# Query preparations: who issues the stores of the query parts, and where the first chunk's second subtraction stands

## The chip, the cores and the metric

The kernel runs on one core of one Trainium2 chip. The metric is the device time of one execution in microseconds (us). The times shown are the median of three runs with the lowest and the highest, and one execution more that was profiled.

## What is computed

Four layers over an input of 16 x 128 x 128 with a context of the same shape. Each layer is an attention block and a feed-forward block, and each block adds to the running x:

```
x = x + L0_xattn(layernorm(x), ctx);  x = x + L0_ffn(layernorm(x))      # 16 heads of 8, rms-normed q and k; ternary weights
x = x + L1_xattn(layernorm(x), ctx, ctx);  x = x + L1_ffn(layernorm(x)) # correlation by FFT; three coupling cycles
x = x + L2_xattn(layernorm(x), ctx, ctx);  x = x + L2_ffn(layernorm(x)) # 16 heads of 8; shared expert and 8 routed experts
x = x + L3_xattn(layernorm(x), ctx, ctx);  x = x + L3_ffn(layernorm(x)) # 16 heads of 8; quantized two-layer net
```

For the two blocks that the change touches (L2_xattn and L3_xattn, the kernel's `l` = 1 and 2):

```
q = layernorm(x) @ Wq + bq          # the query preparation
scores = q k^T / sqrt(8);  attn = softmax(scores);  out = (attn v) @ Wo + bo
```

## The kernel before

The batch of 16 is worked in four chunks `c` of four (`NC` = 4, 512 columns of tokens each). The attention's score matmuls take bf16 operands; so that nothing is lost, each projected query chunk is split into three bf16 parts whose sum is the f32 value. The parts go to DRAM and come back in another layout: for every head the part rows stacked beside each other, 48 deep.

One chunk of a query preparation (`queries_*`, lines 820 to 856 and 932 to 936) is this chain. `dve_rows` normalizes rows into `xn`; TensorE transposes them (`pe_columns`, L1081), ScalarE copies them to `xT` (`act_columns`, L1086). TensorE projects (`pe_project`, L471) into one of two banks of `prob_ps`. ScalarE rounds that to the first part (`act_hi`, L484); TensorE subtracts the part in place by a matmul with minus the identity (`pe_less_hi`, L475); ScalarE rounds the rest to the second part (`act_mid`, L488); TensorE subtracts that one (`pe_less_mid`, L479); ScalarE rounds the third (`act_lo`, L496). Then `sp_store` (L501, L503) waits for the third part and issues two DMAs of 192 KB, one for each half of the partitions. Once they have landed (`stored`, L467), `sp_load` (L628) issues six DMAs of 128 KB that bring the stacked queries of the chunk into its slot (`xall`, `tbuf` and two parts of `wmoe`).

All orders are written out by hand, and each engine works its own list in order. ScalarE in a preparation: hi(c), columns(c+1), mid(c), lo(c), for c = 0 to 3, then the load of its table for the exponential (L1005) and the attention. TensorE: columns(0), project(0), and for c = 1 to 3: columns(c), less_hi(c-1), project(c), less_mid(c-1); then less_hi(3) and less_mid(3), then the attention. SyncE (SP) has for each chunk: the wait for lo(c), two stores, the wait for their landing, six loads. So on SP the stores of chunk 1 stand behind the loads of chunk 0.

The attention starts in `attention_pe` (line 942): scores of batch 0 wait only for the stacked queries of chunk 0 and its keys (`stacks_ready`, line 635), but in TensorE's list they stand behind all of the preparation. Scores (L659), their maximum on VectorE (L725), a transpose of the maxima (L669) and ScalarE's copy of it (`act_maxima`, L809) come before the first exponential (L815). A preparation's four slots of `parts` hold its four chunks, so none of its roundings waits for a store of the same preparation.

`sp_store` and `stored` take the engine as an argument and are used for all layers.

Of the kernel before, what the change touches and what calls it, by code (L numbers as in the profile page):

```python
# [42 lines left out]
def past(n):  # L43

    return n + 1 + LEAD
# [107 lines left out]
def build_program(nc, I, out):  # L153
    with ExitStack() as ctx:
# [6 lines left out]
        def dram(name, shape, dt=F32):  # L161
            return nc.dram_tensor(name, shape, dt, kind="Internal").ap()
# [152 lines left out]
        qk_dram = [dram(f"qk_parts{l}", [2, NC, 2, 3, P // 2, CW], BF16) for l in range(3)]  # L315
# [137 lines left out]
        def qjob(l, c):  # L453
            return RMS_JOBS + K_JOBS + (l - 1) * NC + c
# [4 lines left out]
        def tjob(st, c):  # L459
            return 2 * c + 1 if st == 0 else NC * (1 + st) + c  # L460

        def proj(n):
            return bank[4 + n % 2][:]

        def stored(eng, n):

            eng.wait_ge(s_stored[n % NP], past_dma(n // NP, 2))  # L467

        def pe_project(pe, n, w, xs):
            pe.wait_ge(s_lo, past(n - 2))  # L470
            pe.matmul(proj(n), w, xs, start=True, stop=True).then_inc(s_proj, 1)  # L471

        def pe_less_hi(pe, n):
            pe.wait_ge(s_hi, past(n))
            pe.matmul(proj(n), negid[:], parts[:, n % NP, 1, :], start=False, stop=True, skip_group_check=True).then_inc(s_r1, 1)  # L475

        def pe_less_mid(pe, n):
            pe.wait_ge(s_mid, past(n))
            pe.matmul(proj(n), negid[:], parts[:, n % NP, 0, :], start=False, stop=True, skip_group_check=True).then_inc(s_r2, 1)  # L479

        def act_hi(act, n, bias=0.0):
            act.wait_ge(s_proj, past(n))
            stored(act, n - NP)
            act.activation(parts[:, n % NP, 1, :], proj(n), ACT.Identity, bias=bias).then_inc(s_hi, 1)  # L484

        def act_mid(act, n, bias=0.0):
            act.wait_ge(s_r1, past(n))
            act.activation(parts[:, n % NP, 0, :], proj(n), ACT.Identity, bias=bias).then_inc(s_mid, 1)  # L488
# [5 lines left out]
        def act_lo(act, n, bias=0.0):  # L494
            act.wait_ge(s_r2, past(n))
            act.activation(parts[:, n % NP, 2, :], proj(n), ACT.Identity, bias=bias).then_inc(s_lo, 1)  # L496

        def sp_store(sp, n, dst):

            u = n % NP  # L500
            sp.wait_ge(s_lo, past(n))  # L501
            for half in range(2):
                sp.dma_start(dst[half].rearrange("s p n -> p s n"), parts[64 * half:64 * half + 64, u]).then_inc(s_stored[u], 16)  # L503
# [118 lines left out]
        def sp_load(sp, l, c, w, sem=None):  # L622

            slot = (q_slot, k_slot)[w][c]
            for half in range(2):
                for turn, s0 in enumerate(((0, 1, 0), (0, 0, 1))[w]):
                    r0 = 64 * half + 16 * turn
                    sp.dma_start(slot[r0:r0 + 16].rearrange("p h b t -> p (h b t)"),  # L628
                                 qk_dram[l][w, c, half, s0:s0 + 2].rearrange("s (d h) n -> (s d) (h n)", h=8)
                                 ).then_inc(sem or s_stk[c], 16)  # L630
# [189 lines left out]
        def queries_pe(pe, l):  # L820

            def columns(c):
                pe_columns(pe, tjob(ST_ATT[l], c), c % 2, xn)

            def project(c):
                pe.wait_ge(s_xT, past(tjob(ST_ATT[l], c)))
                pe_project(pe, qjob(l, c), wq[:, l, :], xT[:, c % 2, :])
            columns(0)
            project(0)
            for c in range(1, NC):  # L830
                columns(c)
                pe_less_hi(pe, qjob(l, c - 1))
                project(c)
                pe_less_mid(pe, qjob(l, c - 1))
            pe_less_hi(pe, qjob(l, NC - 1))
            pe_less_mid(pe, qjob(l, NC - 1))

        def queries_act(act, l):
            bias = colbias[:, 2 * l:2 * l + 1]
            act_columns(act, tjob(ST_ATT[l], 0), 0)  # L840
            for c in range(NC):
                act_hi(act, qjob(l, c), bias)
                if c + 1 < NC:
                    act_columns(act, tjob(ST_ATT[l], c + 1), (c + 1) % 2)
                act_mid(act, qjob(l, c), bias)
                act_lo(act, qjob(l, c), bias)

        def queries_dve(dve, l, update):
            update(0)
            update(1)  # L850
            dve_rows(dve, ST_ATT[l], 0)
            dve_rows(dve, ST_ATT[l], 1)
            update(2)
            update(3)
            dve_rows(dve, ST_ATT[l], 2)
            dve_rows(dve, ST_ATT[l], 3)
# [74 lines left out]

        def queries_sp(sp, l):
            for c in range(NC):
                sp_store(sp, qjob(l, c), qk_dram[l][0, c])
                stored(sp, qjob(l, c))
                sp_load(sp, l, c, 0)

# [139 lines left out]
        def pe_columns(pe, t, u, src):  # L1077
            pe.wait_ge(s_xn, past(t - NC))
            pe.wait_ge(s_xT, past(t - 2))
            for k in range(CB):  # L1080
                mm = pe.transpose(bank[u][:, k * P:(k + 1) * P], src[:, u, k, :], ident)  # L1081
            mm.then_inc(s_tr, 1)

        def act_columns(act, t, u):
            act.wait_ge(s_tr, past(t))
            act.activation(xT[:, u, :], bank[u][:], ACT.Copy).then_inc(s_xT, 1)  # L1086
# [1152 lines left out]
        def _(sp):  # L2239
# [31 lines left out]
            for c in range(NC):  # L2271
                next_keys_sp(sp, 0, c)
                late_sp(sp, 2, c)
            late_stored(sp, 2)
            queries_sp(sp, 1)
            for c in range(2):
                attention_sp(sp, 1, c)
# [5 lines left out]
            for t, s in loads5e:  # L2283
                sp.dma_start(t, s).then_inc(s_w5e, 16)
            moe_sp(sp)
            queries_sp(sp, 2)
            for c in range(2):
                attention_sp(sp, 2, c)
# [52 lines left out]
        def _(act):  # L2341
# [23 lines left out]
            corr_act(act)  # L2365
            twist_act(act)
            queries_act(act, 1)
            attention_act(act, 1)
            moe_act(act)
            queries_act(act, 2)  # L2370
            attention_act(act, 2)
            bit_act(act)
# [50 lines left out]
        def _(pe):  # L2423
# [22 lines left out]
            pe.wait_ge(s_w1, 16 * len(loads1))  # L2446
            twist_pe(pe)
            queries_pe(pe, 1)
            attention_pe(pe, 1, None, moe_first_columns_pe)
            pe.wait_ge(s_w5, 16 * len(loads5))  # L2450
            moe_shared_pe(pe)
            moe_pe(pe)
            queries_pe(pe, 2)
            attention_pe(pe, 2, None, bit_first_columns_pe)
            bit_pe(pe)
# [17 lines left out]
```

## Time and profile before

| | us |
|---|---|
| median of 3 runs | 636.12 |
| lowest, highest | 633.58, 638.41 |
| profiled execution, its time | 639.68 |
| profiled execution, its span | 637.9 |
| mean granted TensorE clock, share of full | 0.897 |

The span runs from the first instruction to the last of the profiled execution; 1.78 us of that execution's time lie around it. The profiled execution is 3.56 us above the median. Differences are worked out inside the span and then applied to the median. Engines are named PE (TensorE matmul), PEld (its weight load), DVE (VectorE), ACT (ScalarE), POOL (GpSimd) and SP (SyncE); a q behind a name is the engine's issuing of DMAs. "L503" is line 503 of the kernel.

### The profile page before, as it was taken

The numbers are of one execution on the slowest core, as the hardware profiler recorded it, in microseconds if no ns is written. First come the engines' busy times: TensorE is split into PE (matmuls) and PEld (weight loads), VectorE is DVE, ScalarE is ACT, GpSimd is POOL, SyncE is SP. The second block draws the span as 40 slices with busy tenths as digits, with TensorE's granted clock in tenths as the row PEclk, the third lists the DMA queues.
The fourth block names the chain that finished last, engine by engine and source line by source line (L and its number), as shares of the span: only waits on it lengthen the run. The fifth ranks groups of instructions, "written<-read, shape, count | busy, mean of one in ns | idle before, by whom it ended". The sixth has DMA issues, their size and how long they took to land.

```text
span 637.9 us, 14742 instructions
## 1 busy us (share of the span) xinstructions
PE 528.6 (83%) x5446; PEld 352.1 (55%) x5446; DVE 402.4 (63%) x1095; ACT 341.7 (54%) x586; POOL 182.3 (29%) x264
## 2 busy tenths in 40 slices
PE   3884989989789799566999898989996549999786
PEld 3772545657667222224666556589995226655344
DVE  5755759874947276846888445334442827899487
ACT  3653647763442555164777531234552346767896
POOL 3345312341202000140025223603333410444461
PEclk9987979996975799886999899989998678999879
DMA  6299961000549800038525192135111786300001
GB/s 185 60 238 266 223 141 30 3 3 1 158 93 217 207 1 0 1 78 142 109 81 101 52 343 76 54 72 91 50 49 54 143 141 125 57 30 2 2 17 50
DMA packets 46213, 59.74 MB, mean 94 GB/s; under 512 B 9056, under 2 KB 37088, under 8 KB 43840
## 3 DMA queue, kind: packets, MB, share of 16 engines
q1 hardware_dynamic: 42016, 48.03, 32.8%
q0 software_dynamic: 3168, 10.38, 7.3%
q8 instruction: 45, 0.74, 0.5%
q10 hardware_dynamic: 960, 0.40, 0.2%
q14 instruction: 24, 0.20, 0.1%
HBM read 38.91 MB, written 19.88 MB: 92 GB/s over the span
## 4 chain that ended last, share of the span: by engine, by line
PE 57%; DVE 21%; ACT 8%; issue 7%; DMA 5%; SPq 2%; ACTq 0%; POOLq 0%; DVEq 0%; POOL 0%
PE chain_ps L699 7%; DVE negm L725 6%; PE score_ps L659 4%; PE prob_ps L681 4%; PE chain_ps L1810 3%; PE score_ps L1803 3%; PE prob_ps L1803 3%; PE prob_ps L686 3%; PE chain_ps L720 3%; PE prob_ps L1779 3%; PE prob_ps L1529 2%; PE prob_ps L471 2%; PE prob_ps L1753 2%; PE prob_ps L669 2%; PE chain_ps L709 2%
## 5 line engine op out<-in xcount | busy, mean ns | idle before, releaser
L725 DVE TENSOR_REDUCE negm<-score_ps 128x8 f32<-128x1024 f32 x96 | 117.4, 1223 | 51.6 <-PE score_ps L659 50.3
L815 ACT ACTIVATE probs<-prob_ps 128x1024 f32<-128x1024 f32 x96 | 95.2, 1024 | 11.7 <-PE prob_ps L686 10.7
L1041 POOL TENSOR_TENSOR rstd<-vareps,neg_half 128x4 f32<-128x4 f32 x24 | 25.2, 1048 | 211.6 <-DVE vareps L784 211.6
L699 PE MATMUL chain_ps<-probs,v_in 128*18 128x128 f32 x1536 | 64.3, 287 | 2.2 <-ACT probs L815 1.3
L809 ACT ACTIVATE maxrows<-prob_ps 128x512 bf16<-128x512 bf16 x48 | 28.7, 597 | 38.3 <-PE prob_ps L669 38.2
L699 PEld LDWEIGHTS chain_ps<-probs,v_in 128*18 128x18 f32 x1536 | 35.1, 100 | 17.4 <-issue 8.9
L681 PE MATMUL prob_ps<-maxrows,selb 48*128 48x512 bf16 x192 | 39.3, 406 | 0.0
L1963 POOL DMA_INDIRECT y_dram<-yo,xr x23 | 22.0, 957 | 57.3 <-DVE yo L1897 57.3
L1890 DVE TENSOR_TENSOR tws<-tws,prob_ps 128x512 f32<-128x512 f32 x23 | 15.8, 688 | 27.6 <-PE prob_ps L1803 27.6
L803 ACT ACTIVATE attT<-chain_ps 128x128 f32<-128x128 f32 x48 | 13.3, 278 | 36.0 <-PE chain_ps L715 36.0
L659 PE MATMUL score_ps<-k_own,xall 48*128 48x128 bf16 x192 | 13.0, 276 | 17.8 <-DVE negm L725 11.9
L1081 PE MATMUL score_ps<-cst,xn 128*128 128x128 f32 x64 | 12.6, 335 | 16.8 <-DVE xn L1073 16.8
L768 DVE TENSOR_TENSOR x_sb<-x_sb,chain_ps 128x128 f32<-128x128 f32 x48 | 13.8, 288 | 19.1 <-PE chain_ps L720 17.6
L1073 DVE TENSOR_SCALAR xn<-x_sb,mv,rstd 128x128 f32<-128x128 f32 x80 | 24.6, 407 | 1.6 <-PE score_ps L1081 1.0
L1810 PE MATMUL chain_ps<-wmoe,tws 128*128 x184 | 24.5, 276 | 0.6 <-DVE yo L1897 0.6
L1803 PE MATMUL score_ps<-xs,ymask 128*128 128x128 f32 x184 | 24.4, 275 | 0.2 <-issue 0.2
L1803 PE MATMUL prob_ps<-xs,ctx_in 128*128 128x128 f32 x184 | 24.3, 275 | 0.0
L1501 DVE SCALAR_TENSOR_TENSOR tbuf<-tbuf,sc,acoef 128x512 f32<-128x512 f32 x12 | 9.0, 748 | 22.0 <-ACT tbuf L1587 22.0
L1810 PEld LDWEIGHTS chain_ps<-wmoe,tws 128*128 128x128 f32 x184 | 22.3, 192 | 0.9 <-issue 0.8
L1086 ACT ACTIVATE xT<-score_ps 128x512 f32<-128x512 f32 x12 | 7.2, 597 | 29.2 <-PE score_ps L1081 29.2
L1840 ACT ACTIVATE tws<-score_ps 128x512 f32<-128x512 f32 x23 | 13.7, 597 | 16.6 <-PE score_ps L1803 16.6
L1803 PEld LDWEIGHTS score_ps<-xs,ymask 128*128 128x128 f32 x184 | 22.4, 192 | 0.4 <-issue 0.4
(360 smaller groups left out, 1308.3 us busy)
## 6 DMA issues: line engine op xcount, KB each, us to landing
qk_parts<-parts SPq DMA_DIRECT2D x48, 192.0 KB, 5.3
wmoe<-qk_parts SPq DMA_DIRECT2D x48, 128.0 KB, 5.6
wmoe<-in_L_ffn_W SPq DMA_DIRECT2D x24, 256.0 KB, 6.1
v_rows<-wmoe SPq DMA_DIRECT2D x12, 432.0 KB, 6.1
v_in<-v_rows SPq DMA_DIRECT2D x12, 432.0 KB, 5.3
wmoe<-qk_parts POOLq DMA_DIRECT2D x24, 128.0 KB, 7.7
k_own<-qk_parts SPq DMA_DIRECT2D x24, 128.0 KB, 4.4
k_own<-qk_parts POOLq DMA_DIRECT2D x12, 128.0 KB, 6.7
```

The source lines that it names most:

```text
L659: mm = pe.matmul(score_ps[:, half, j * P:(j + 1) * P], q[:, h, :], k[:, h, :], start=True, stop=True)
L681: pe.matmul(prob_ps[pair][:, half, :], selb[r, pair, :], maxrows[r, :], start=True, stop=False)
L686: mm = pe.matmul(prob_ps[pair][:, half, j * P:(j + 1) * P], k[:, h, :], q[:, h, :], start=False, stop=j == GH - 1)
L699: mm = pe.matmul(chain_of(n)[OW * j:OW * j + 18, pair * P:(pair + 1) * P], w, probs[:, pair, half * 512 + j * P:half * 512 + (j + 1) * P], ...
L725: dve.tensor_reduce(negm[:, n % 2, pair, :], score_ps[:].rearrange("p f (h k) -> p (f h) k", h=GH), AX.X, ALU.max, negate=True).then_inc(s ...
L809: act.activation(maxrows[:], prob_ps[0][:, 0, 0:GH * P // 2].bitcast(BF16), ACT.Copy).then_inc(s_mt, 1)
L815: act.activation(probs[:, pair, :], prob_ps[pair][:].rearrange("p f n -> p (f n)"), ACT.Exp, scale=float(1 / np.sqrt(HD))).then_inc(s_exp, 1)
L1041: pool.tensor_tensor(rstd[:, cs], vareps[:, cs], neg_half[:, 0:CB], ALU.pow).then_inc(s_rstd, 1)
L1073: ins = dve.tensor_scalar(xn[:, u, k, :], x_sb[:, b, :], mv[:, b, 0:1], rstd[:, bass.ds(b, 1)], ALU.subtract, ALU.mult)
L1803: mm = pe.matmul(ps[:, f * P:(f + 1) * P], w[:, u, f * P:(f + 1) * P], xs[:, u, :], start=True, stop=True)
L1810: mm = pe.matmul(bank[7][:, 0:P], gl[:, n % 2, f * P:(f + 1) * P], wslice(e, 2 * FF + f * P, P), start=(f == 0), stop=(f == FK - 1))
L1963: pool.indirect_dma_start(y_dram, bass.IndirectOffsetOnAxis(ap=xr_token[:, n % NR, :], axis=0), yo[:, n % 2, :], None).then_inc(s_placed[n ...
```

## The change

ScalarE issues the two stores of a chunk itself, right behind lo(c); it waits for its own lo(c) to be done, as SP did. SP keeps the wait for the landing and the six loads. On TensorE the second subtraction of chunk 0 moves ahead of the projection of chunk 1; for the later chunks the order stays. It touches the preparations of `l` = 1 and 2, which run once each; layer 0 has a preparation of its own, which is left as it is.

```diff
             for c in range(1, NC):
                 columns(c)
                 pe_less_hi(pe, qjob(l, c - 1))
+                if c == 1:
+                    pe_less_mid(pe, qjob(l, 0))
                 project(c)
-                pe_less_mid(pe, qjob(l, c - 1))
+                if c > 1:
+                    pe_less_mid(pe, qjob(l, c - 1))
             pe_less_hi(pe, qjob(l, NC - 1))
             pe_less_mid(pe, qjob(l, NC - 1))
...
                 act_mid(act, qjob(l, c), bias)
                 act_lo(act, qjob(l, c), bias)
+                sp_store(act, qjob(l, c), qk_dram[l][0, c])
...
         def queries_sp(sp, l):
             for c in range(NC):
-                sp_store(sp, qjob(l, c), qk_dram[l][0, c])
                 stored(sp, qjob(l, c))
                 sp_load(sp, l, c, 0)
```

## Rows read from the trace of the kernel before

**Rows 1.** The page: chain that ended last, shares of the span by engine
```profile
PE 57%; DVE 21%; ACT 8%; issue 7%; DMA 5%; SPq 2%; ACTq 0%; POOLq 0%; DVEq 0%; POOL 0%
```

**Rows 2.** Chain of waits, preparation of l = 1: start us, us, what
```profile
275.18 1.13 PE prob_ps L471 x2
276.31 0.23 PE prob_ps L479
...
276.56 0.70 ACT parts L496
...
277.34 0.58 SPq L503
...
283.43 4.91 DMA xall<-qk_parts
...
288.58 0.63 PE score_ps L659 x8
```

**Rows 3.** Chain of waits, preparation of l = 2
```profile
507.80 0.70 ACT parts L496
...
514.05 5.22 DMA xall<-qk_parts
...
519.51 0.63 PE score_ps L659 x8
```

**Rows 4.** Timeline, l = 1: start us, us, engine, line, what, [idle before it <-releaser]
```profile
275.07 0.69 ACT L488 ACTIVATE parts<-prob_ps,colbias 128x512 bf16<-128x512 f32 x1
...
277.15 0.68 ACT L484 ACTIVATE parts<-prob_ps,colbias 128x512 bf16<-128x512 f32 x1
...
279.75 0.69 ACT L496 ACTIVATE parts<-prob_ps,colbias 128x512 bf16<-128x512 f32 x1 [0.75 <-PE prob_ps L479]
280.33 0.68 ACT L484 ACTIVATE parts<-prob_ps,colbias 128x512 bf16<-128x512 f32 x1
...
283.52 0.68 ACT L484 ACTIVATE parts<-prob_ps,colbias 128x512 bf16<-128x512 f32 x1
...
285.43 0.61 PE L479 MATMUL prob_ps<-parts,negid 128*128 128x512 bf16 x1 [0.78 <-ACT parts L488]
...
293.66 0.60 ACT L809 ACTIVATE maxrows<-prob_ps 128x512 bf16<-128x512 bf16 x1 [5.39 <-PE prob_ps L669]
```

**Rows 5.** Timeline, preparation of l = 2
```profile
505.67 0.69 ACT L488 ACTIVATE parts<-prob_ps,colbias 128x512 bf16<-128x512 f32 x1
...
514.76 0.68 ACT L484 ACTIVATE parts<-prob_ps,colbias 128x512 bf16<-128x512 f32 x1
...
516.67 0.39 PE L479 MATMUL prob_ps<-parts,negid 128*128 128x512 bf16 x1 [0.78 <-ACT parts L488]
```

**Rows 6.** Line L503 and line L628: duration ns min/median/max of one DMA issue
```profile
L503 SPq DMA_DIRECT2D qk_parts<-parts x48: 580/612/757, 25.8 to 533.2; - x48
L628 SPq DMA_DIRECT2D xall<-qk_parts x12: 308/420/957, 280.7 to 514.1; - x12
```

**Rows 7.** Timeline, start of the kernel: DMA issues on ScalarE and SP
```profile
0.72 0.46 ACTq L2235 DMA_DIRECT2D x_sb<-in_x  x1
1.21 0.52 ACTq L2344 DMA_DIRECT2D wraw<-in_L_xattn_Wkv  x1
1.65 0.50 SPq L2244 DMA_DIRECT2D wraw<-in_L_xattn_Wq  x1
```

**Rows 8.** Line L503, chunk 1's stores of l = 1: time to landing
```profile
L503 SPq DMA_DIRECT2D qk_parts<-parts x2: 581/596/612, 283.9 to 284.5; - x2
DMA to landing us min/median/max: 4.5/4.6/4.6
```

**Rows 9.** Line L628: engines that waited for the loads, us and times
```profile
  PE score_ps L659: 5.0, 2
```

**Rows 10.** Busy time by stretch: PE, PEld, DVE, ACT, POOL, granted clock, DMA
```profile
273.00:274.00 1.00, 1.00 (x4) 0.56 (x3) 0.96 (x3) 0.32 (x1) 0.70 (x1) 0.50 0.00 0
276.00:277.00 1.00, 1.00 (x6) 0.42 (x4) 0.87 (x4) 0.44 (x1) 0.52 (x1) 1.00 0.00 0
284.00:285.00 1.00, 0.39 (x1) 0.10 (x1) 0.00 (x0) 0.52 (x2) 0.00 (x0) 1.00 1.11 148
286.00:287.00 1.00, 0.03 (x1) 0.00 (x0) 0.00 (x0) 0.91 (x2) 0.00 (x0) 0.50 0.52 70
518.00:519.00 1.00, 0.00 (x0) 0.00 (x0) 0.00 (x0) 1.00 (x1) 0.00 (x0) 0.50 1.08 257
```

**Rows 11.** Timeline: projections L471 at either clock level, transposes L1081 at the high one
```profile
271.57 2.07 PE L471 MATMUL prob_ps<-xT,wq 128*128 128x512 f32 x2 [0.69 <-ACT xT L1086]
...
278.37 1.13 PE L471 MATMUL prob_ps<-xT,wq 128*128 128x512 f32 x2
...
279.55 0.60 PE L1081 MATMUL score_ps<-cst,xn 128*128 128x128 f32 x4
```

## Prediction

> **What bounds the kernel now.** I read the page first, then the chain of waits over the two query preparations, then the timeline of the same stretches. Over the whole span the chain is mostly TensorE and VectorE; SP's issuing is 2% and DMA 5% of it [rows 1]. The change touches two stretches of some 20 us, one in each of the layers l = 1 and 2, so what counts is which wait ends last there.
>
> The chain of waits of l = 1 runs: the projection of chunk 1 on TensorE, the second subtraction of chunk 0 behind it, lo(0) on ScalarE, the first chunk's stores on SP from 277.34, their landing, the six loads of which the last is issued at 283.43 and takes 4.91 us, and the first scores at 288.58 [rows 2]. l = 2 is the same: lo(0) at 507.80, the last load at 514.05 with 5.22 us, scores at 519.51 [rows 3]. So before, the first chunk's trip to DRAM and back sets the start of each attention, and the rest of the preparation (chunks 1 to 3) runs in its shade: TensorE ends its last subtraction at 285.43 + 0.61 = 286.04 in l = 1 and at 516.67 + 0.39 = 517.06 in l = 2 [rows 4, 5], 2.5 us ahead of the scores in both. That 2.5 us is all the slack the preparation has.
>
> **The reordering.** mid(0) ends at 275.07 + 0.69 = 275.76, but the subtraction waits behind the projection of chunk 1 until 276.31 and lo(0) starts at 276.56 [rows 2, 4]. With the subtraction first it starts some 0.05 us behind mid(0), takes 0.38 us at the high clock level (0.39 in rows 5), and lo(0) starts at about 276.24: 0.32 us sooner. In l = 2 mid(0) ends at 506.36 [rows 5]; the subtraction then probably runs at the low level, 0.61 us as the one in rows 4, and lo(0) starts at about 507.06 instead of 507.80: 0.74 us sooner. Its price: the projection of chunk 1 moves from 275.18 to about 276.2 and ends at 277.3 instead of 276.3. Behind it stands hi(1) on ScalarE, which began at 277.15 [rows 4]. That delay is covered by ScalarE's new stores (below, hi(1) cannot start before 278.3); were they free, it would cost hi(1) 0.2 us.
>
> **SP's list.** SP loses 16 store issues and 8 waits (two layers, four chunks, two DMAs each). The first chunk's loads can start as much sooner as its stores: 0.3 and 0.7 us. The later chunks' loads come sooner by several us, as their stores no longer queue behind loads. That is worth nothing: engines waited for these loads only twice, 5.0 us together, both for chunk 0 [rows 9].
>
> **ScalarE's list, the term that decides.** ScalarE gains 16 DMA issues and 8 waits for its own lo. No row shows a store of this form issued by ScalarE. Bounds: ScalarE's own issues at the kernel's start took 0.46 and 0.52 us, where SP's took 0.50 beside them; the store on SP takes 0.61 in the median, 0.76 at most [rows 6, 7]. The issuing engine seems not to matter and the form does, so I take SP's price for this form: two issues with the gap between them 1.24 us; the low bound is 0.97 (two of 0.46), the high bound 1.56. Before them lies the hand-over behind lo, 0.08 us as from lo's end (276.56 + 0.70) to the issue at 277.34 [rows 2], and behind them about 0.05 us to hi.
>
> One turn of a chunk before: hi(1) at 277.15, lo(1) at 279.75, so 2.60 us from hi to lo, and hi(2) at 280.33: 3.18 us a turn [rows 4]. After: 2.60 + 0.69 (lo) + 0.08 + 1.24 + 0.05 = 4.66 us. ScalarE is on this cycle, with no idle time to take the issues into, because the wait for lo(c) keeps hi(c+1) behind them.
>
> l = 1: lo(0) 276.24, ends 276.93; stores until 278.25; hi(1) at 278.30; hi(3) two turns later at 287.62. From hi(3) to the end of the last subtraction it was 286.04 - 283.52 = 2.52 us [rows 4]. One more term: that stretch's first subtraction still ran at the high level then; the clock had fallen by 286 [rows 10], so both now run low, + 0.22. End 290.36, scores at 290.4 against 288.58: + 1.8 us.
>
> l = 2: lo(0) 507.06, ends 507.75, hi(1) at 509.12, hi(3) at 518.44. From hi(3) to the end of the subtraction it was 517.06 - 514.76 = 2.30 us, both at the high level [rows 5]; at 518 the clock is low [rows 10], + 0.44. End 521.18, scores at 521.2 against 519.51: + 1.7 us.
>
> Do the loads of chunk 0 still come in time? ScalarE's stores of chunk 1 now run beside them, from about 281.7 (hi(1) at 278.30 + 2.60 + 0.69 + 0.08), where they used to follow at 283.9. They share the DMA engines, but the total is the same: before, loads and these stores were all done by 284.5 + 4.6 = 289.1 [rows 8]. Started 0.3 us sooner, they are all done by 288.8 even if the store goes wholly in front. That is ahead of 290.4. The Trainium skill, "DMA: Bandwidth & Descriptors", section "Issuing engines are not separate DMA queues", speaks against a gain from the move: DMAs issued by several engines run interleaved on the same DMA engines, and only the sequencer's issue time is saved. By that rule alone the sum would be the reordering's - 1.0 us and nothing more, the number of rival (b); it does not price the issue time put on ScalarE, which the rows above do.
>
> ScalarE itself: it ends its last stores at about 292.2, loads its table and is free at 293.9. Its first attention work, L809, began at 293.66 and moves to 295.5 with the scores [rows 4], so this is covered by 1.6 us; without that cover each further us would count.
>
> Behind the first scores everything in the attention hangs on them and on TensorE, so I let the two delays pass to the end whole. Sum: + 1.8 + 1.7 = + 3.5 us. For the profiled execution 639.68 + 3.5 = 643.2; that execution lies 3.56 above the median, so for the median 636.12 + 3.5 = 639.6 us, 0.55% longer.
>
> **The rivals.** (a) The forecast's mechanism with its bounds: at 0.97 for the pair, three pairs stand ahead of the last subtraction, so each layer loses 0.8 less: + 1.9; at 1.56 each loses 1.0 more: + 5.4. So 638.0 to 641.5. Chance 0.60.
>
> (b) Opposite side: the issues are cheap on ScalarE, or overlap its roundings, and the loads of chunk 0 still end last. The point from which it decides: the last subtraction must end before the loads, which takes (290.4 - 288.6) / 3 = 0.6 us off the pair of 1.24, so about 0.32 us an issue; in l = 2 0.34. Then the gain of the reordering stands: - 0.3 - 0.7, so 635.1. For it: a load's issue takes 0.31 us at the least [rows 6]. Against it: no store and no issue of ScalarE is below 0.46 in any row. Chance 0.13, with the cases in which the two meet at about no change.
>
> (c) The clock falls inside the preparation. TensorE has 1.13 + 0.60 + 0.39 + 0.39 = 2.5 us of work in a turn [rows 5, 11], which was 3.18 us long and would be 4.66. A projection takes 1.13 us at the high and 2.07 at the low level [rows 11], and it lies between hi and lo, with the subtraction behind it: about + 1.2 us for each of the turns of chunks 1 and 2 that falls. All four turns: + 4.8, so 644.4; one or two: 640.8 to 642.0. For it: in both preparations the level fell where TensorE had little to do, in l = 1 after a stretch with 0.39 busy of 1 us [rows 10]. Against it: that was less than the 54% that remain here. The Trainium skill, "TensorE: Matmul & The Clock Gate", section "What's actually happening", has the low clock as the default and activity as what releases it; the fall at 286 agrees. Chance 0.17, 0.08 of it beyond 642.5.
>
> (d) An issue on ScalarE is held up, because loads of SP fill the rings: SP's load issues reach 0.96 where the median is 0.42 [rows 6]. Once to four times 0.54 us: + 0.5 to + 2.2 on top, 640.1 to 641.8. Chance 0.10.
>
> **How the numbers follow.** The likeliest is (a) at 639.6. The range goes from (b) at about 635.5 (part of its chance left below) to 643.2, which leaves out the far end of (c); the median of three runs itself scatters by some 2 us [the table: 633.58 to 638.41]. Inside 1% of 636.12, which is about what a measurement of this kernel can tell from no change, lie 629.8 to 642.5: (a), (b), (d) and the mild cases of (c). Slower by over 1% is the far end of (c) with its 0.08 and a tail of scatter: 0.12. Faster by over 1% has no mechanism, as the whole trip that is shortened gives 1.0 us: 0.02. Likeliest case's own range: 638 to 641.5.
>
> **What the changed profile would show.** The idle time before the first L659 in each layer is no longer ended by the DMA of `xall`, but by ScalarE's last mid (L488) through the subtraction L479; L503 appears on ACTq at about 0.6 us each; hi to hi of ScalarE is 4.6 to 4.7 us instead of 3.2; lo(0) starts 0.3 us (l = 1) and 0.7 us (l = 2) sooner behind the first xn of the preparation; the stretch from hi(1) to the first scores is some 12 us instead of 11.4. The forecast is wrong if L659 is still released by `xall`, which is (b), if L471 shows 2 us in chunks 2 or 3, which is (c), or if an ACTq issue of L503 exceeds 0.8 us, which is (d).

## The result

| | before | changed |
|---|---|---|
| median of 20 runs, us | 636.12 | 640.78 |
| lowest, highest | 632.63, 642.31 | 635.88, 647.69 |
| profiled execution, span | 637.9 | 635.4 |
| first xn to first scores, l = 1 | 19.99 | 22.19 |
| first xn to first scores, l = 2 | 20.30 | 21.61 |

The ratio (time of the changed kernel over that of before) is 1.0077 with a 95% interval of 1.0047 to 1.0106: the changed kernel is 4.9 us slower (3.0 to 6.7), where + 3.5 was forecast. Every ratio here leaves out the executions that lie over 1.5% above the fastest of their kernel (1 of 20 of the changed kernel's, 6 of 12 with the late stores below). The profiled executions can't be set against each other by their spans: the changed one is 2.5 us shorter, having reached the first xn of l = 1's preparation at 262.75 instead of 268.59, ahead of all that was changed. Executions of one kernel scatter by some 10 us. So this text measures a preparation by a stretch inside it: from the start of its first xn on DVE to the start of the first score matmul, as the chain of waits gives it. Here these two stretches grew by 2.2 and 1.3 us.

The chain of waits of the changed kernel, preparation of l = 1 (start us, us, what), which answers to [rows 2]:

```profile
262.75 0.16 DVE xn L1076
...
269.96 0.40 PE prob_ps L479
...
270.39 0.70 ACT parts L496
...
271.10 0.67 ACTq L503
...
271.81 0.62 ACTq L503
...
275.14 0.70 ACT parts L496
...
275.86 0.59 ACTq L503
...
276.48 0.63 ACTq L503
...
280.14 0.69 ACT parts L496
...
280.85 0.58 ACTq L503
...
281.47 0.63 ACTq L503
...
284.33 0.61 PE prob_ps L479
284.94 0.58 PE score_ps L659 x8
```

The chain no longer goes through SP, the landing or `xall`. It goes through three turns of ScalarE, each with its two store issues, and from the last subtraction (L479) straight to the scores. The issues on ScalarE took nearly what they take on SP, the longest of them 0.67 us, so the prediction's rival (d), issues held up beyond 0.8 us, is out. Line L503 of the changed kernel, duration of an issue, min/median/max ns; SP's row is now layer 0 and the key preparations, and the second row is new against [rows 6]:

```profile
L503 SPq DMA_DIRECT2D qk_parts<-parts x32: 580/612/1075, 26.5 to 204.4; - x32
L503 ACTq DMA_DIRECT2D qk_parts<-parts x16: 582/625/673, 271.1 to 517.5; - x16
```

ScalarE and TensorE in the timeline of the changed kernel, l = 1, which answers to [rows 4]:

```profile
272.53 0.69 ACT L484 ACTIVATE parts<-prob_ps,colbias 128x512 bf16<-128x512 f32 x1 [1.46 <-issue]
...
277.21 0.69 ACT L484 ACTIVATE parts<-prob_ps,colbias 128x512 bf16<-128x512 f32 x1 [1.39 <-issue]
...
278.44 1.23 PE L471 MATMUL prob_ps<-xT,wq 128*128 128x512 f32 x2
279.47 0.63 PE L479 MATMUL prob_ps<-parts,negid 128*128 128x512 bf16 x1
...
282.20 0.69 ACT L484 ACTIVATE parts<-prob_ps,colbias 128x512 bf16<-128x512 f32 x1 [1.38 <-issue]
```

Here hi(c), mid(c) and lo(c) are ScalarE's first, second and third rounding of chunk c, and a turn is the time from one hi to the next. hi(1), hi(2) and hi(3) start at 272.53, 277.21 and 282.20: turns of 4.68 and 4.99 us, each hi behind 1.4 us in which ScalarE does nothing but issue. The second turn is longer because the clock fell in it: the granted clock is 0.66 of full from 279 to 280 and 0.50 behind that, and the subtraction L479 takes 0.63 us instead of 0.38.

### The profile page after: what moved, and what is told of

It is laid out like the page before. It is cut to its first block, busy times and chain, and to the rows that moved or that the text cites. A ratio compares the mean times of both kernels' runs of the same rounds, so it can differ in the third digit from the quotient of the medians.

```text
span 635.4 us, 14729 instructions
## 1 busy us (share of the span) xinstructions
PE 521.5 (82%) x5433; PEld 348.2 (55%) x5446; DVE 402.3 (63%) x1095; ACT 342.4 (54%) x586; POOL 182.2 (29%) x264
## 4 chain that ended last, share of the span: by engine, by line
PE 56%; DVE 22%; ACT 9%; issue 6%; DMA 3%; ACTq 1%; SPq 1%; another core or an unknown queue 0%; POOL 0%; POOLq 0%; DVEq 0%
PE chain_ps L699 7%; DVE negm L725 6%; PE score_ps L659 4%; PE prob_ps L681 4%; PE chain_ps L1813 3%; PE score_ps L1806 3%; PE prob_ps L1806 3%; PE prob_ps L686 3%; PE chain_ps L720 2%; PE prob_ps L1532 2%; PE prob_ps L1782 2%; PE prob_ps L471 2%; DVE stats_all L789 2%; PE prob_ps L1756 2%; DVE xn L1076 2%
## 5 line engine op out<-in xcount | busy, mean ns | idle before, releaser
L1084 PEld LDWEIGHTS score_ps<-cst,xn 128*128 128x128 f32 x64 | 9.3, 171 | 28.2 <-DVE xn L1076 24.7
L768 DVE TENSOR_TENSOR x_sb<-x_sb,chain_ps 128x128 f32<-128x128 f32 x48 | 13.8, 288 | 16.7 <-PE chain_ps L720 15.2
```

## Which part costs: the two halves of the change alone

**The reordering alone.** The kernel before with

```diff
+                if c == 1:
+                    pe_less_mid(pe, qjob(l, 0))
                 project(c)
-                pe_less_mid(pe, qjob(l, c - 1))
+                if c > 1:
+                    pe_less_mid(pe, qjob(l, c - 1))
```

> The kernel before with the reordering alone: the second subtraction of chunk 0 ahead of the projection of chunk 1, all stores on SP. The measure for each layer is the stretch from the first xn (DVE) of the preparation to the first score matmul; before it is 19.99 us (l = 1) and 20.30 us (l = 2), in the changed kernel 22.2 and 21.6. Theory A (ScalarE's issues cost, the reordering gains): lo(0) starts 7.64 us behind the first xn in both layers instead of 7.97 and 8.59, as in the changed kernel, and the first scores follow as much sooner: 19.7 and 19.4 us, so -1.3 us in all, ratio 0.998. Rival B (the reordering is what costs, since the projection of chunk 1 is pushed back by 1 us and all later chunks with it): the stretches get longer than before, by up to 1 us each. The projection of chunk 1 ends some 0.2 us behind the point at which hi(1) used to start, which A says is hidden behind the loads.

Measured: stretches of 19.69 and 20.00 us, 0.3 us less than before in each. lo(0) starts 7.64 us behind the first xn in l = 1 and 7.86 in l = 2. Its chain of waits in l = 1 is that of before, with everything 0.33 us sooner up to the first load:

```profile
269.19 0.16 DVE xn L1076
...
276.83 0.70 ACT parts L496
...
277.61 0.58 SPq L503
...
280.94 0.32 SPq L628
...
283.15 5.48 DMA xall<-qk_parts
...
288.88 0.63 PE score_ps L659 x8
```

That is 0.6 us in all, where 1.3 was expected. Two things are short. In l = 2 the subtraction ran at the low level (0.61 us), so lo(0) came 0.74 us sooner and not 0.95. And the last load took 5.48 us here and 5.66 in l = 2, where it was 4.91 and 5.22 [rows 2, 3], so that part of the gain went again in the landing: 0.74 us sooner at the stores of l = 2 became 0.3 at the scores. The ratio to before is 1.0020 (0.9988 to 1.0051): 0.6 us of 636 can't be told from nothing. Rival B, that the reordering is what costs, would have lengthened these stretches; it falls.

**The stores alone.** The kernel before with `sp_store(act, ...)` behind `act_lo` and without SP's `sp_store`, TensorE's order untouched.

> The kernel before with the stores alone moved to ScalarE, TensorE's order as before. Theory A: lo(0) at 7.97 and 8.59 us behind the first xn as before, then two issues of 0.6 us between lo and hi in every turn, a turn of 4.67 us instead of 3.18; first scores at 22.5 us in both layers, so +4.7 us in all, ratio 1.007, about 1.3 us longer than the changed kernel. Rival B (the reordering costs): shorter than the changed kernel, near the time before. Rival C (the first chunk's loads are slowed by the stores that ScalarE issues beside them): the first scores are still released by the DMA of xall.

Measured: 23.11 and 22.47 us, + 3.1 and + 2.2 against before; ratio 1.0144 (1.0099 to 1.0189). Rival B falls here too, and so does rival C: the scores follow the last subtraction directly. l = 2 is as expected in its sum (22.47 for 22.5), in part by luck: lo(0) came 0.36 us sooner than expected, and the last two subtractions ran at the low level. The times are longer than the stretches explain: the ratio makes + 9.2 us (6.3 to 12.0), the stretches + 5.3. In l = 1 one turn is longer by 0.9 us, and its timeline says why:

```profile
278.03 0.69 ACT L484 ACTIVATE parts<-prob_ps,colbias 128x512 bf16<-128x512 f32 x1 [1.38 <-issue]
...
279.26 1.83 PE L471 MATMUL prob_ps<-xT,wq 128*128 128x512 f32 x2
280.88 0.63 PE L479 MATMUL prob_ps<-parts,negid 128*128 128x512 bf16 x1
...
283.62 0.69 ACT L484 ACTIVATE parts<-prob_ps,colbias 128x512 bf16<-128x512 f32 x1 [1.38 <-issue]
```

The projection of chunk 3 ran mostly at the low level, 1.83 us instead of 1.13, and the turn is 5.59 us instead of 4.7. That is the prediction's rival (c), in one turn.

## Is it the issue time, or the traffic?

**Small DMAs.** The kernel before, real stores on SP as they were, and behind each lo(c) on ScalarE two DMAs of 6 KB (the same 64 partitions and 3 parts, 16 elements of each) to a scratch tensor that nothing reads:

```diff
+        def small_store(act, l, c):
+            n = qjob(l, c)
+            act.wait_ge(s_lo, past(n))
+            for half in range(2):
+                act.dma_start(small_dram[l][c, half].rearrange("s p n -> p s n"),
+                              parts[64 * half:64 * half + 64, n % NP, :, 0:16]).then_inc(s_small, 16)
...
                 act_lo(act, qjob(l, c), bias)
+                small_store(act, l, c)
```

> The kernel before (all real stores on SP, TensorE's order as before) with two small DMAs added to ScalarE behind each lo(c): the same 64 partitions x 3 parts, but 16 elements each, 6 KB instead of 192 KB, to a scratch tensor. They carry next to no bytes, so only ScalarE's issue time is added; the real stores go as before. Theory A (issue time on ScalarE's cycle): issues of about 0.6 us each, turns of 4.67 us, first scores at 22.5 us behind the first xn in both layers as in the stores-only kernel (23.1 and 22.5), +4.7 us or more in all, ratio 1.007 to 1.014. If the issue's price goes with the bytes, its rows are shorter, down to 0.3 us, and the stretches come down to 20. Rival C (contention of the real stores with the loads): stretches as before, 20.0 and 20.3 us, since hardly any bytes are added.

Measured: 23.62 and 25.20 us, ratio 1.0160 (1.0103 to 1.0217). With one thirty-second of the bytes the issues took as long. The line of the small DMAs:

```profile
L844 ACTq DMA_DIRECT2D small_parts<-parts x16: 582/630/885, 272.8 to 523.2; - x16
```

The turn that neither of the disturbances below reached, hi(1) to hi(2) of l = 1, took 4.70 us, where the changed kernel has 4.68. So it is ScalarE's waiting for lo(c) and issuing that costs, and neither the bytes nor contention for the DMA engines. Two things made it worse than expected. SP and ScalarE now often issue at the same moment, and the pair on ScalarE takes up to 1.60 us then. And the clock stayed or went low for three of the turns. Its timeline in l = 2:

```profile
503.28 2.08 PE L473 MATMUL prob_ps<-xT,wq 128*128 128x512 f32 x2 [0.69 <-ACT xT L1098]
...
506.54 1.24 SPq L505 DMA_DIRECT2D qk_parts<-parts  x2
506.54 1.54 ACTq L844 DMA_DIRECT2D small_parts<-parts  x2
508.18 0.69 ACT L486 ACTIVATE parts<-prob_ps,colbias 128x512 bf16<-128x512 f32 x1 [1.67 <-issue]
...
509.41 2.08 PE L473 MATMUL prob_ps<-xT,wq 128*128 128x512 f32 x2
...
514.02 0.69 ACT L486 ACTIVATE parts<-prob_ps,colbias 128x512 bf16<-128x512 f32 x1 [1.39 <-issue]
```

hi(1) to hi(2) is 5.84 us here instead of 4.68, with the projection at 2.08 us.

## How many issues, and where

**One half each.** The changed kernel with ScalarE issuing one of the two DMAs of each store and SP the other, so one issue in a turn of ScalarE instead of two:

```diff
-                sp_store(act, qjob(l, c), qk_dram[l][0, c])
+                half_store(act, qjob(l, c), qk_dram[l][0, c], 1)
...
+                half_store(sp, qjob(l, c), qk_dram[l][0, c], 0)
                 stored(sp, qjob(l, c))
```

(`half_store` is `sp_store` with one of its two DMAs.)

> The changed kernel with one half of each chunk's store issued by ScalarE and the other half by SP. Theory A: one issue of 0.6 us a turn instead of two, so a turn of 4.05 us; hi(1) at 9.1 us, hi(3) at 17.2 us and the last subtraction's end at 19.7 to 19.9 us behind the first xn; the loads of chunk 0 would be ready at 18.6 us, so ScalarE's chain still ends last, by 1 us: stretches of 19.8 to 20.0 us, -0.2 and -0.4 us against before, ratio 0.999. That is the point of the forecast where the cost of the issues has just eaten the gain. Rival C (contention of ScalarE's stores with the loads): first scores released by the DMA of xall, later than 20.3 us.

Measured: 19.96 and 19.64 us, ratio 1.0012 (0.9978 to 1.0047). This is close to the balance point, but not in the order that was expected: the last subtraction ended 19.5 and 19.4 us behind the first xn, with the clock high, and in both layers the load of `xall` released the scores 0.5 and 0.2 us later, where ScalarE's chain was to end last by 1 us. The loads came later than the 18.6 us expected. Splitting the first store over two engines bought nothing: on SP alone it was 3.33 us from the first issue to the first load (277.61 to 280.94 in the reordering alone), with both halves issued at once 3.31 us. And the last load took 5.76 and 5.51 us to land. The chain of waits, l = 1:

```profile
273.40 3.31 DMA qk_parts<-parts
...
276.72 0.32 SPq L634
...
278.94 5.76 DMA xall<-qk_parts
...
284.94 0.63 PE score_ps L665 x8
```

**Late stores.** The changed kernel with the stores of chunks 1 to 3 behind the loop:

```diff
-                sp_store(act, qjob(l, c), qk_dram[l][0, c])
+                if c == 0:
+                    sp_store(act, qjob(l, c), qk_dram[l][0, c])
+            for c in range(1, NC):
+                sp_store(act, qjob(l, c), qk_dram[l][0, c])
```

> The changed kernel with the stores of chunks 1 to 3 moved behind lo(3) in ScalarE's list; chunk 0's stores stay right behind lo(0). ScalarE issues all 8 stores a layer as in the changed kernel, but only one pair lies ahead of the last subtraction. Theory A (it is the three pairs inside the cycle that cost, not the number of issues): last subtraction ends 18.7 us behind the first xn, scores are released by the DMA of xall at 19.7 and 19.4 us, -1.2 us in all, ratio 0.998. ScalarE is then free for the first copy of maxima at 24.8 us, just when that is wanted, so up to 0.3 us of it may show again. Rival D (any DMA issue on ScalarE costs wherever it stands): slower than before by about 3.5 us, as the changed kernel.

Measured: 19.56 and 19.47 us, ratio 0.9983 (0.9940 to 1.0025). The same number of issues on ScalarE, and the stretches have lost the 3.5 us; rival D falls by them. The times by themselves are a weak witness: the median of all 12 is 636.87 us, beside 634.10 of all of before. What costs is the issues between lo(c) and hi(c+1). ScalarE's timeline in l = 1:

```profile
279.63 0.69 ACT L488 ACTIVATE parts<-prob_ps,colbias 128x512 bf16<-128x512 f32 x1
281.07 0.69 ACT L496 ACTIVATE parts<-prob_ps,colbias 128x512 bf16<-128x512 f32 x1 [0.75 <-PE prob_ps L479]
281.66 0.68 ACT L484 ACTIVATE parts<-prob_ps,colbias 128x512 bf16<-128x512 f32 x1
...
283.99 0.69 ACT L496 ACTIVATE parts<-prob_ps,colbias 128x512 bf16<-128x512 f32 x1 [0.48 <-PE prob_ps L479]
283.99 4.53 ACTq L503 DMA_DIRECT2D qk_parts<-parts  x6
288.56 1.28 ACT L1011 ACT_TABLE_LOAD   x1 [3.88 <-issue]
289.85 0.20 ACT L1011 ACTIVATE table<-eps 128x1 f32<-128x1 f32 x1
289.96 0.58 ACT L809 ACTIVATE maxrows<-prob_ps 128x512 bf16<-128x512 bf16 x1
```

Six issues in a row took 4.53 us: five of 0.58 to 0.65 and one of 1.24, for which nothing in the trace gives a reason (SP issued nothing in that time); in l = 2 six took 3.93. The copy of the maxima still started 4.9 us behind the first scores (5.1 before), so the cover lasted just long enough.

The rows show one thing more. The first of the six, chunk 1's, starts together with lo(3) at 283.99 and runs beside it: an issue that need not wait for the rounding in front of it doesn't wait for ScalarE to be idle. In the changed kernel each pair stores the part that ScalarE has just rounded, so the 0.69 us of lo(c) and the 1.25 us of the pair stand one behind the other. No run issues the stores of chunk c-1 behind lo(c), inside the loop but free to run beside it; what that would cost isn't shown.

## The clock

**The changed kernel once more**, to see how far executions differ.

> The changed kernel once more, for a second profile and beside the other variants on one chip. Theory A with the clock steady: 22.2 and 21.6 us as in its first profile. Theory E (the longer turns let the clock fall earlier in some executions, as in the stores-only kernel where a projection in l = 1 ran at the low level): stretches differ from execution to execution by up to 1.2 us a turn, and the whole is 3.4 to 6 us over the kernel before.

Measured: 22.22 and 21.94 us, + 3.9 us in all against before where the first profile had + 3.5; ratio 1.0123 (1.0074 to 1.0172), which is + 7.8 us (4.7 to 10.9) where 3.4 to 6 was expected. In l = 2 the second subtraction of chunk 0 ran at the low level this time (0.62 us instead of 0.39), and the rest is as in the first profile. The projection of chunk 1 behind it took 1.91 us there, which ScalarE's first stores covered; no later turn of either layer had a projection over 1.3 us.

**The changed kernel with filler matmuls** in TensorE's idle time of the preparation, meant to keep the clock up; their product is used by nothing:

```diff
+        def warm(pe, n):
+            for k in range(n):
+                pe.matmul(bank[3][:, 0:2 * P], identb[:], selb[:].rearrange("p a n -> p (a n)"), start=True, stop=True)
...
                 columns(c)
+                if c > 1:
+                    warm(pe, (10, 18)[c - 2])
```

and 22 and 4 more ahead of the last two subtractions.

> The changed kernel with filler matmuls (256 columns, 0.11 us at the high level, their product used by nothing) in TensorE's idle time of the preparation: 10 behind the transposes of chunk 2, 18 behind those of chunk 3, 22 ahead of the last first subtraction and 4 ahead of the last second one. They fit into the time that TensorE waits for ScalarE's issues. Theory A alone: no change but the last two subtractions at the high level, -0.2 us a layer: 22.0 and 21.4 us. Theory E (part of the loss is the clock): in the times it is 1 to 2 us faster than the changed kernel beside it, ratio to before 1.005 instead of 1.0077. The clock would stay high up to the scores, so the next stretch, from the first scores to the first update of x (16.75 us in the changed kernel), may come down as well.

Measured: 21.76 and 22.09 us, ratio 1.0109 (1.0068 to 1.0150), against 1.0123 of the changed kernel beside it. In l = 1 the last subtraction was at the high level and the stretch 0.4 us shorter; in l = 2 the clock came up one projection later, ahead of the first filler, and ate that. From there on the granted clock was 1.00 up to the first scores in both layers, and the turn from hi(2) to hi(3) took 4.81 and 4.68 us. It fell to 0.50 within 2.2 us behind the scores, and that stretch stayed at 16.6 and 16.7 us. The times of the two kernels can't be told apart, and against before they are + 6.9 us (4.3 to 9.5) where the stretches give + 3.6. So this doesn't show that the clock accounts for the part of the loss that the profiles lack.

**A version that beats both: reordering, stores on SP, fillers around the start of the attention.** In the preparations of before the clock fell ahead of the scores [rows 10] and came back 10.3 us behind them in l = 1 (granted clock 0.56 from 298 to 299, 1.00 behind that), so all of the attention's start ran at the low level. `warm` from above, in the reordering-alone kernel:

```diff
+            warm(pe, 8)
             pe_less_hi(pe, qjob(l, NC - 1))
+            warm(pe, 4)
             pe_less_mid(pe, qjob(l, NC - 1))
+            warm(pe, 16)
```

and 8 fillers each behind both score groups of batch 0 and behind its transpose of the maxima.

> A version meant to beat both: the reordering alone, all stores on SP, and filler matmuls (256 columns) in TensorE's idle time around the start of the attention: 8 ahead of the last first subtraction, 4 ahead of the last second one, 16 behind it while the loads of chunk 0 are under way, 8 behind each of batch 0's two score groups, 8 behind the first transpose of maxima. Expected: stretch from the first xn to the first scores 19.7 and 20.0 us as in the reordering alone; from there to the first update of x 16.3 and 16.8 us before, where the clock is low for 10 us; if the fillers hold it high, 14 us. In all -0.6 - 4 us, ratio 0.993. If the level falls all the same, the fillers run at 0.21 us each and put up to 1.5 us a layer in front of the scores.

Measured: ratio 0.9937 (0.9903 to 0.9971), 631.41 us in the median beside 635.21 of before on that chip. The stretches to the first scores were 19.91 and 20.37 us, no better than before. In l = 1 one store's issue took 1.00 us. In l = 2 the projections of chunks 1 and 2 took 1.71 and 1.24 us and pushed TensorE's list back, so that the 16 fillers ended last, 0.3 us behind the landing of `xall`, and the scores followed them with no wait (chain of waits, l = 2; L822 is the filler). That cost some 0.1 us, as the scores follow a landing of `xall` by 0.24 us elsewhere:

```profile
515.91 0.39 PE prob_ps L479
516.30 1.75 PE prob_ps L822 x16
518.05 0.37 PE score_ps L659 x8
```

The gain is behind them: from the first scores to the first update of x it took 14.31 and 14.26 us, against 16.28 and 16.79 in the profile of before. Busy time by stretch (columns as in [rows 10], first duration, then PE, PEld, DVE, ACT, POOL, granted clock, DMA) with the fillers:

```profile
290.00:292.00 2.00, 1.52 (x22) 1.02 (x20) 1.91 (x4) 0.14 (x1) 0.00 (x0) 1.00 1.06 131
292.00:294.00 2.00, 1.95 (x35) 1.25 (x32) 1.48 (x2) 0.88 (x2) 0.00 (x0) 1.00 1.06 131
```

and the kernel before in the same windows, which lie 1.1 us nearer to its first scores:

```profile
290.00:292.00 2.00, 0.61 (x8) 0.34 (x8) 1.27 (x2) 0.00 (x0) 0.00 (x0) 0.50 1.09 197
292.00:294.00 2.00, 1.15 (x12) 0.69 (x12) 1.70 (x4) 0.34 (x1) 0.00 (x0) 0.50 1.07 131
```

TensorE's clock stands at its high level (1.00, which is 2.4 GHz) where it was at the low one (0.50, 1.2 GHz). The profiles account for 4.5 us between first scores and first update, and the times for 4.0 (1.8 to 6.2).

## Why the prediction was right

**What bounds, and what takes its place.** The step that decided, that ScalarE's chain overtakes the loads of chunk 0 because only 2.5 us of slack lie under them, holds: in the changed kernel the scores follow L479 with no wait, and no engine waited for a load.

**The price of an issue.** SP's price for this form was taken, 0.61 us and 1.24 the pair. ScalarE's median is 0.625, pairs 1.25 to 1.33. The small DMAs, 0.63 with a thirty-second of the bytes, show that the bytes don't set it. Had the kernel's first issues on ScalarE been taken (0.46), the forecast would have been + 1.9.

**The turn.** 4.66 us forecast, 4.68 (l = 1) and 4.67 us (l = 2: 504.21 to 508.88) measured for chunk 1. The turn of chunk 2 in l = 1 was 4.99, by the clock, for which the sum has no term.

**The reordering's gain.** In l = 1 lo(0) came 7.64 instead of 7.97 us behind the first xn: 0.33 against 0.32 forecast. In l = 2 it came 0.95 sooner instead of 0.74, because the subtraction ran at the high level and not at the low one as assumed. That and the first subtraction of chunk 3, which was still high (0.39 us), make l = 2 + 1.3 instead of + 1.7; in l = 1 the clock makes it + 2.2 instead of + 1.8. The two errors, + 0.4 and - 0.4 us, cancel in the sum, so that it comes out at + 3.5 us exactly is luck.

**Loads and contention.** The loads of chunk 0 were covered, as forecast. The last of l = 1 took 5.9 us to land beside ScalarE's stores, where it was 4.9 before [rows 2] and 5.5 in the reordering alone, and it was hidden: issued at 276.8, landed by 282.8, scores at 284.9. Behind the first xn that is 20.0 us, where the forecast's bound (288.8) gives 20.2 and the reordering alone 19.4. So the stores took the loads' head start in l = 1, as the bound allowed.

**What was left short.** The time is + 4.9 us where the profile's stretches give + 3.5; the interval holds both, but the second measurement (1.0123, at least + 4.7) doesn't hold the 3.5, and the stores alone and the changed kernel with fillers lie as far above their stretches. The forecast let the delays pass to the end whole; the stretch behind the scores doesn't explain the rest. From there to the first update of x it took 16.75 and 16.76 us in the first profile (before 16.28 and 16.79), + 0.4, but 16.70 and 15.93 in the second, - 0.4. Rival (c), given 0.17, is real in kernels with the same turn: one turn in the stores alone, three with the small DMAs, at + 0.9 to 1.2 us each. That it also strikes in a part of the changed kernel's executions could fill the gap, but its two profiles show it in no turn that counts beyond 0.3 to 0.4 us, and the fillers didn't settle it. It stays open.

## What to carry to other kernels

An engine that issues the store of what it has just computed waits for its own result and then for the issue, and computes nothing meanwhile: before moving an issue to it, ask whether that engine is on the cycle that ends last, and price the issue by a row of the same form and not by its bytes. If the engine must issue, put the issues that nobody waits for behind the loop. And where a profile shows the matmul clock low at the start of a phase behind a wait, fillers in the wait can be worth more than shortening the wait (here 4.0 us against the 0.6 of the reordering's stretches), as long as they don't themselves end last.

## What the runs showed of the hardware

- The duration of an issue didn't go by the bytes: 64 partitions x 3 pieces took 0.63 us (median) with 6 KB and with 192 KB on ScalarE and 0.61 on SP with 192 KB, while the loads of 128 KB in another form took 0.42 [rows 6].
- An issue that waited for nothing ran beside a rounding on the same engine: in the late stores the first of six and lo(3) both start at 283.99.
- Where two engines issued a pair at the same moment, the second issue of one of them took longer: with the small DMAs that of ScalarE took 0.87 to 0.89 us three times and that of SP 0.86 once, where 0.61 to 0.63 is usual. Single issues also took long with no other of these two engines issuing: 1.24 us on ScalarE in the late stores, 1.56 on SP in the reordering alone.
- Two halves of a store issued at once by two engines were no sooner landed than issued one behind the other: 3.31 and 3.34 us from the first issue to the first dependent load in the two layers, against 3.33 in both.
- The reordering of one subtraction, worth 0.3 us by the chain, can't be found in the times of a kernel that scatters by 10 us. A stretch inside the profile finds it.
